# Attention scores from two float32r pieces, with scores and maxima in two row halves of the array and the causal masks on VectorE and GpSimd

**Profiler page.** How to read it: one execution, slowest core, us unless ns; L and a number is a source line. 1 busy time by engine, 2 the same in 40 slices (tenths; PEclk the granted TensorE clock), 3 DMA queues, 4 the chain that set the end, 5 groups by cost and what they waited for, 6 DMA issues and landing times. The chain is left out here.

```text
span 1996.2 us, 28066 instructions
## 1 busy us (share of the span) xinstructions
PE 1571.0 (79%) x10220; PEld 686.2 (34%) x10220; DVE 1216.1 (61%) x1973; ACT 985.7 (49%) x2143; POOL 382.9 (19%) x581
## 2 busy tenths in 40 slices
PE   2499777976896698869987699887999889941598
PEld 1144333433443343322222232222322232211598
DVE  3466555644664475857765578666777678512365
ACT  0055443543454355546765366654676566730243
POOL 3002103200320022011100131002210020004466
PEclk8599888978998798979998799988999899975799
DMA  4110120113011201211123100121011200017531
GB/s 132 72 47 28 70 99 33 44 67 97 22 51 73 83 33 67 94 56 62 74 80 125 57 33 28 70 81 40 33 43 70 82 33 12 12 56 241 181 90 52
DMA packets 66722, 135.73 MB, mean 68 GB/s; under 512 B 9786, under 2 KB 44861, under 8 KB 61645
## 3 DMA queue, kind: packets, MB, share of 16 engines
q1 hardware_dynamic: 63264, 125.55, 18.4%
q0 software_dynamic: 3328, 8.41, 1.2%
HBM read 85.95 MB, written 55.61 MB: 71 GB/s over the span
## 5 line engine op out<-in xcount | busy, mean ns | idle before, releaser
L753 DVE TENSOR_REDUCE NM<-slot 128x1 f32<-128x1024 f32 (+7 forms) x1024 | 976.1, 986 | 444.8 <-PE slot L545 333.9
L714 ACT ACTIVATE PT<-stb 128x512 f32<-128x512 f32 (+3 forms) x1792 | 879.5, 554 | 728.4 <-PE stb L638 456.6
L545 PE MATMUL slot<-KALL,QALL 96*128 96x512 bf16 (+3 forms) x1664 | 503.7, 372 | 50.5 <-DMA QALL<-q_scratch 24.1
L607 PE MATMUL OB<-PT,VG 128*32 128x512 f32 (+3 forms) x3584 | 450.8, 576 | 4.9 <-ACT PT L714 4.2
L638 PE MATMUL stb<-QALL,KALL 99*128 99x512 bf16 x1280 | 407.7, 393 | 24.9 <-PEq L289 12.1
L638 PEld LDWEIGHTS stb<-QALL,KALL 99*128 99x128 bf16 x1280 | 109.3, 99 | 347.8 <-ACT PT L714 243.2
L545 PEld LDWEIGHTS slot<-KALL,QALL 96*128 96x128 bf16 x1664 | 151.2, 102 | 205.9 <-DVE NM L753 62.6
L540 PE MATMUL slot<-KALL,QALL 96*128 96x128 bf16 x512 | 120.0, 235 | 108.9 <-DMA QALL<-q_scratch 36.7
L853 POOL TENSOR_SCALAR NMP<-NM 128x16 bf16<-128x16 f32 x64 | 13.2, 206 | 803.7 <-DVE NM L753 729.4
L632 PE MATMUL stb<-QALL,KALL 99*128 99x128 bf16 x512 | 111.6, 230 | 29.3 <-PEq L289 18.9
L540 PEld LDWEIGHTS slot<-KALL,QALL 96*128 96x128 bf16 x512 | 51.8, 101 | 216.3 <-issue 117.1
(11 more groups left out here) (116 smaller groups left out, 1133.1 us busy)
## 6 DMA issues: line engine op xcount, KB each, us to landing
KALL<-k_scratch SPq DMA_DIRECT2D x32, 576.0 KB
QALL<-q_scratch SPq DMA_DIRECT2D x96, 192.0 KB
heads_scratch<-OT SPq DMA_DIRECT2D x32, 512.0 KB, 3.7
sorted_scratch<-in_no_token SPq DMA_DIRECT2D x8, 962.5 KB
XS<-sorted_scratch SPq DMA_DIRECT2D x40, 192.5 KB, 2.4
q_scratch<-parts SPq DMA_DIRECT2D x48, 128.0 KB, 2.1
k_scratch<-parts SPq DMA_DIRECT2D x7, 768.0 KB, 3.6
NUM<-heads_scratch SPq DMA_DIRECT2D x8, 512.0 KB, 4.8
```

The lines of the kernel that those rows point to most:

```text
L545: last = nc.tensor.matmul(slot(it)[:, c:e], w, KS[g][0:MROW, j, c:e], start=True, stop=True)
L607: last = nc.tensor.matmul(OB[32 * j:32 * j + 32, off:HALF], VG[g][:, kt, j, :], PT[:, n % 2, j, off:HALF], start=(kt == 0), stop=(kt == la ...
L714: nc.scalar.activation(PT[:, n % 2, j, off:HALF], stb[:, m % 3, off:HALF], ACT.Exp, scale=SCALE).then_inc(exp_done, 1)
L753: emptied(nc.vector.tensor_reduce(NM[:, half, at:at + 1], slot(it)[:, 0:keys], AX.X, ALU.max, negate=True), it)
```

**Starting point.**

| | before |
|---|---|
| median of 3 runs | 1999.42 us (1996.1 to 2004.06) |
| profiled execution, span | 1996.2 us |
| TensorE busy | 1571.0 us, 79% |
| TensorE weight loads | 686.2 us, 34% |
| VectorE busy | 1216.1 us, 61% |
| ScalarE busy | 985.7 us, 49% |
| GpSimd busy | 382.9 us, 19% |
| DMA | 135.73 MB, mean 68 GB/s |

**Reference program.**

```python
x = x + _layernorm(_L0_attn_ref(_layernorm(x), ...))   # causal, rotary
x = x + _layernorm(_L0_ffn_ref(_layernorm(x), ...))    # full attention, then experts

attn = jnp.einsum('bhqd,bhkd->bhqk', q, k) / math.sqrt(dk)
causal = jnp.triu(jnp.full((T, T), -jnp.inf, dtype=attn.dtype), k=1)
attn = jax.nn.softmax(attn + causal, axis=-1)
scores = jnp.einsum('bhqk,bhkd->bhqd', attn, v)
...
scores = jnp.einsum('bhqd,bhkd->bhqk', q, k) / jnp.sqrt(jnp.float32(D))
attn = jax.nn.softmax(scores, axis=-1)
o = jnp.einsum('bhqk,bhkd->bhqd', attn, v)
x = x + (o @ wo + bo)
hn2 = _layernorm(x, ln2_g, ln2_b).reshape(-1, h)
idx = jnp.argmax(hn2 @ gate_w + gate_b, axis=-1)
```

**Change tried.** q and k are cut into two float32r pieces instead of three bfloat16 pieces, so that a score contracts 32 rows of products. The stack of rows is held twice: on partitions 0 to 63 (low) for the score matmuls, with the three rows of maxima behind it, and on partitions 64 to 127 (high) for the max matmuls. A score matmul and a half of a max unit (512 keys) now follow each other in TensorE's order. The matmuls that add causal masks are gone: for the maxima VectorE adds a triangle in the pass that reduces (one instruction with two operands, which also writes a bfloat16 result), and for the scores GpSimd sets the upper triangle of the four diagonal blocks of a step to zero after the exponential. Stacks are kept for two groups at a time instead of four, and each is loaded while others are in use; q and k scratch alternates between two copies. The preparation moves to the start of an iteration, its finishing to step 20, and the two inner loops over batches are unrolled. The plan of the remaining steps and pieces that only changed their indentation are left out.

```diff
-NPART = 3
+NPART = 2
 STACK = NPART * NPART * D
-MROW = 96
-KROWS = MROW + NPART
+MPART = 3
+MROW = STACK
+KROWS = MROW + MPART
+LOW, HIGH = 0, 64
+ROWS = 64
 Q_OUT = 16 * NPART * 2
...
-STACK_IN = 16 * (1 + NPART)
+STACK_IN = 16 * NPART * 2
...
-CUTS = ("sum", "0", "1", "2", "3")
+CUTS = ("sum", "0", "1")
...
+    cuts = CUTS[prep == 2:]
+    if prep:
+        at(2, ("stats", "n1"))
+        at(4, ("norm", "n1"))
...
+        r = 20
+        at(r, ("at",))
...
+        if g == 2:
+            side[g, 1] += [("load", "L", g + 1)]
+            if prep:
+                side[g, 4] = side.get((g, 4), []) + [("load", "U", g + 2)]
+        elif g == 3:
+            if prep:
+                side[g, 1] += [("load", "U", g + 2), ("load", "L", g + 1)]
+                side[g, 3] += [("vg", 0), ("vg", 1), ("vg", 2)]
+        else:
+            side[g, 1] += [("load", "U", g + 2), ("load", "L", g + 1)]
...
-    q_d = scratch("q_scratch", [NPART, D, G, 2 * HG * HALF], BF16)
-    k_d = scratch("k_scratch", [NPART, P, T], BF16)
+    q_d = scratch("q_scratch", [2, NPART, D, G, 2 * HG * HALF], F32)
+    k_d = scratch("k_scratch", [2, NPART, P, T], F32)
...
-        QALL = sb("QALL", [KROWS, G, 2, HG, HALF], BF16, att)
-        KALL = sb("KALL", [KROWS, G, HG, T], BF16, att)
-        QS, KS = [QALL[:, g] for g in range(G)], [KALL[:, g] for g in range(G)]
+        QALL = sb("QALL", [P, 2, 2, HG, HALF], F32R, att)
+        KALL = sb("KALL", [P, 2, HG, T], F32R, att)
+        TRI = sb("TRI", [P, T], F32, att)
+        JUNK = sb("JUNK", [P, 2, T], BF16, att)
+        KT1 = sb("KT1", [P, T], F32, att)
+        KT2 = sb("KT2", [P, T], F32, att)
+        kparts = sb("kparts", [P, NPART, T], F32R, att)
...
-        late_loads = [(MASKS[:], masks), (KALL[STACK:KROWS].rearrange("p g h t -> p (g h t)"), key_rows),
-                      (QALL[STACK:MROW].rearrange("p g s h t -> p (g s h t)"), key_rows[0:MROW - STACK])]
+        late_loads = [(MASKS[:], masks)]
...
-        def iteration(a=None, prep=None, prep_b=None, post=None, post_b=None, clear=False):
+        def iteration(k, a=None, prep=None, prep_b=None, post=None, post_b=None, clear=False):
+            here, ahead = (k + 1) % 2, k % 2
...
-                if piece == "1":
-                    return eng.tensor_tensor(t1[:], t1[:], out3[:, 0, :], ALU.subtract)
-                if piece == "2":
-                    return copy(out3[:, 1, :], t1[:])
-                return eng.tensor_tensor(out3[:, 2, :], t1[:], out3[:, 1, :], ALU.subtract)
+                return eng.tensor_tensor(out3[:, 1, :], t1[:], out3[:, 0, :].bitcast(F32), ALU.subtract)
...
-                    def load_stack(g):
-
-                        kv = k_d.rearrange("j (d h) t -> (j d) h t", d=D)[:, HG * g:HG * (g + 1), :]
-                        kv = kv.rearrange("r h t -> r (h t)").unsqueeze(0).to_broadcast([NPART, NPART * D, HG * T])
-                        sp.dma_start(KS[g][0:STACK].rearrange("r h t -> r (h t)"), kv).then_inc(stack_in[g], 16)
+                    def load_stack(part, n):
+
+                        g, buf = n % G, n % 2
+                        side = ahead if spread or n >= G else here
+                        base, full = (LOW, low_in[g]) if part == "L" else (HIGH, high_in[g])
+                        if n >= G or spread:
+
+                            sp.wait_ge(parts_out, Q_OUT + 16)
+                        if a and part == "L" and n >= 2:
+
+                            sp.wait_ge(exp_done, HG * per_group * (n - 1))
+                        if a and part == "U" and n >= 3:
+
+                            wait_slot_emptied(sp, ("max", n - 2, HG * NT - 1, a == 1))
                         for i in range(NPART):
-                            qv = q_d[i, :, g].unsqueeze(0).to_broadcast([NPART, D, HG * T])
-                            sp.dma_start(QS[g][i * NPART * D:(i + 1) * NPART * D].rearrange("r s h t -> r (s h t)"), qv)\
-                                .then_inc(stack_in[g], 16)
-                        ends[stack_in[g]] = STACK_IN
+                            rows_i = slice(base + i * NPART * D, base + (i + 1) * NPART * D)
+                            kv = k_d[side].rearrange("c (d h) t -> d c h t", d=D)[:, :, HG * g:HG * (g + 1), :]
+                            sp.dma_start(KALL[rows_i, buf].rearrange("r h t -> r (h t)").bitcast(F32),
+                                         kv.rearrange("d c h t -> d c (h t)")).then_inc(full, 16)
+                            qv = q_d[side, i, :, g].unsqueeze(1).to_broadcast([D, NPART, HG * T])
+                            sp.dma_start(QALL[rows_i, buf].rearrange("r s h t -> r (s h t)").bitcast(F32),
+                                         qv).then_inc(full, 16)
+                        ends[full] = STACK_IN
...
-                    def do_max(it):
+                    def do_max(it, part):
                         j, qt, keys = units(it)
-                        g, causal = it[1], it[3]
-                        if a is None:
-
-                            pe.wait_ge(s_late, 16 * len(late_loads))
-                        if g in (0, G - 1):
-
-                            pe.wait_ge(stack_in[g], STACK_IN)
-                        wait_slot_free(pe, it)
-                        w = QS[g][0:MROW, qt // 4, j, qt % 4 * P:(qt % 4 + 1) * P]
-                        at = qt * P if causal else T
-                        if causal:
-
-                            nc.tensor.matmul(slot(it)[:, at:at + P], w, KS[g][0:MROW, j, at:at + P],
-                                             start=True, stop=False)
-                            last = nc.tensor.matmul(slot(it)[:, at:at + P], idb[:], mask_q, start=False, stop=True)
-                        for c in range(0, min(at, keys), HALF):
-                            e = min(c + HALF, at)
-                            last = nc.tensor.matmul(slot(it)[:, c:e], w, KS[g][0:MROW, j, c:e], start=True, stop=True)
-                        last.then_inc(slot_full[slot_of(it) % 2], 1)
+                        g = it[1]
+                        if part * HALF >= keys:
+                            return
+                        if part == 0:
+                            if a is None or g != 1:
+
+                                pe.wait_ge(high_in[g], STACK_IN)
+                            wait_slot_free(pe, it)
+                        w = QALL[HIGH:HIGH + ROWS, g % 2, qt // 4, j, qt % 4 * P:(qt % 4 + 1) * P]
+                        c, e = part * HALF, min((part + 1) * HALF, keys)
+                        last = nc.tensor.matmul(slot(it)[:, c:e], w, KALL[HIGH:HIGH + ROWS, g % 2, j, c:e],
+                                                start=True, stop=True)
+                        if e == keys:
+                            last.then_inc(slot_full[slot_of(it) % 2], 1)
...
-                    def item(it):
-                        {"max": do_max, "turn": do_turn, "side": do_side}[it[0]](it)
+                    def item(it, part=None):
+
+                        if it[0] == "max":
+                            for c in (0, 1) if part is None else (part,):
+                                do_max(it, c)
+                        elif not part:
+                            {"turn": do_turn, "side": do_side}[it[0]](it)
 
                     def weigh(step, n):
 
-                        g, half, kt, off, _, last_kt, chunk = step
+                        g, half, kt, off, diag, last_kt, chunk = step
                         pe.wait_ge(exp_done, HG * (n + 1))
+                        if diag:
+
+                            pe.wait_ge(masked, sum(x[0][4] for x in ticks[:n + 1]))
...
+                            if g and half == 0:
+                                pe.wait_ge(low_in[g], STACK_IN)
                         for j in range(HG):
                             m = HG * n + j
                             if m >= 3:
                                 pe.wait_ge(exp_done, m - 2)
-                            o = stb[:, m % 3, :]
-                            w = KS[g][:, j, kt * P:(kt + 1) * P]
-                            if diag:
-                                nc.tensor.matmul(o[:, off:off + P], w, QS[g][:, half, j, off:off + P], start=True, stop=False)
-                                last = nc.tensor.matmul(o[:, off:off + P], idb[:], mask_k, start=False, stop=True)
-                                if off + P < HALF:
-                                    last = nc.tensor.matmul(o[:, off + P:HALF], w,
-                                                            QS[g][:, half, j, off + P:HALF], start=True, stop=True)
-                            else:
-                                last = nc.tensor.matmul(o[:, off:HALF], w, QS[g][:, half, j, off:HALF],
-                                                        start=True, stop=True)
-                            last.then_inc(st_full, 1)
-                            if j == 0 and mine:
-                                item(mine[0])
-                            if j == 2:
```

(117 more changed lines are left out.)

171 lines of the change are left out of this document (79 added, 92 removed).

**Effect.** The kernel now needs 5.9% more time.

The changed kernel is slower: 2120.54 us, median of 5 runs (2114.81 to 2149.3), against 1999.42 us before. The ratio is 1.0594, 95% interval 1.0568 to 1.0619.

What follows compares the result with a forecast made beforehand. The prediction took TensorE in attention to bound the kernel, VectorE after the change; 152 us from the second layer and 120 from the first, 272 less 12 deducted, gave 1740 us, range 1600 to 1930.

Steps and rivals of the forecast that it cites:

- If float32r keeps bfloat16's pace: Second-layer step: four float32r pairs, 0.85 us, plus the weighted sum, about 1.07, make 1.9 us of TensorE work.
- float32r at plain float32's pace: Rival: 512 columns cost about 0.85 us, a second-layer step 4.4 instead of 3.8, kernel near 2130 us; slower given 0.14.
- VectorE then sets the pace: Second layer: VectorE's 174 us plus 33 us of stalls make 207 instead of 245 us.
- The gain in the second layer, 38 us a batch: Second-layer attention: 38 us saved in each of four batches, 152 in all, with VectorE setting the pace.
- The gain in the first layer, 30 us a batch: First-layer attention: 30 of 155 us saved in each of four batches, 120 in all, with masks off TensorE.
- The lower clock: Lower granted clock once TensorE idles more: 12 us deducted, together with selects waiting behind GpSimd work and wider stack loads.

**Why the prediction was wrong.**

The spans of the two attention layers in the profiled executions, in us, put the parts side by side (four batches each):

| kernel | median | first layer | clock there | second layer |
|---|---|---|---|---|
| before | 1999 | 738 | 0.87-0.92 | 925 |
| changed | 2121 | 840 | 0.66-0.68 | 981 |
| changed, weighted sum one matmul earlier | 1979 | 810 | 0.68-0.72 | 852 |
| changed, max units whole | 1945 | 747 | 0.72-0.77 | 868 |
| before, masks moved and finishing late | 1991 | 781 | 0.82-0.84 | 859 |
| before, finishing late alone | 1905 | 715 | 0.87-0.92 | 860 |

The medians are of several runs, the spans of one execution each (2148 us for the changed kernel). The 981 us of the changed kernel are borne out by the run with the first layer's score matmuls doubled, which leaves the second layer as it was and shows 979 there; so most of the 30 us by which that execution is too long should lie in the 840.

**The main cause of the slower time is the order of the instructions, not their cost.** A max unit is the scores of 128 queries by up to 1024 keys, made a second time for the softmax maximum. The change splits a unit into two halves and issues the weighted sum of the step before between the halves of the second unit. There are only two slots (PSUM buffers) for units. A slot's turn therefore holds the maximum on VectorE (1.18 us), its release (0.19), the first half (0.39), the weighted sum (1.00), and the second half with its signal (0.57): 3.33 us, and the steps of the second layer at the full clock are 3.34 us apart, where the kernel before needed 2.83. Moving the weighted sum one score matmul earlier, with nothing else changed, brought these steps to 2.66 us and the kernel from 2121 to 1979 us; issuing the units whole, with the weighted sum left in its place, brought them to 2.92 and the kernel to 1945. Either takes away more than the whole loss of 121 us.

The two differ in the first layer. There the earlier weighted sum gave back at most 30 us and left TensorE's wait for VectorE as it was (78.8 and 79.0 us); whole units gave back up to 93 and took it to 43.8. So the turn with the weighted sum in it is shown for the second layer; how the order acts in the first, where the clock is low, is shown only by its total.

**"If float32r keeps bfloat16's pace": it does.** A 512-column float32r matmul shows 0.39 us alone where bfloat16 showed 0.395, and pairs in two row halves begin together, the next pair 0.23 us later when TensorE waits for nothing. The strongest way that was named against the forecast, float32r at plain float32's pace, came out at nearly the measured time (2130 us) but by a mechanism that did not happen: the right number was no evidence for it. Nor does its price of 0.85 us for 512 columns follow from the row that it names, where eight records, two for each of four strips that run together, take 1.07 us. The Trainium skill's page TensorE: Matmul & The Clock Gate (Part 3, "The mechanism") lets matmuls of different row groups run at once; the trace agrees, a score and a max matmul both start at 1504.33 us.

**"VectorE then sets the pace": this step failed.** The forecast took the busy time that remained on each engine and set the largest, VectorE's, as the new pace. No engine's busy time set it; a chain through two engines and two buffers did, in which TensorE's 1 us of weighted sum was counted once per slot turn. The forecast read the wait of VectorE for max tiles as TensorE's lack of time, and did not read the new order of issue against the number of slots.

**The gain in the second layer, 38 us a batch, was mis-sized and put down to the wrong part.** Some 20 us a batch are there once the order is mended (210 to 224 instead of 240 to 248 us), but the kernel before with nothing but its finishing moved to step 20 has them too: 221 to 228 us. In the kernel before, TensorE had stood 16.6 us in one such batch, 77.8 us in seven batches of both layers, waiting for GpSimd's product with the reciprocals, which waits for a transfer; the forecast did not look at this part of the diff. What float32r and the row halves add in the second layer is then 860 against 852 or 868 us: nothing to speak of, although with the earlier weighted sum the median step is 0.16 us shorter (2.67 against 2.83). The forecast compared 1.9 us of TensorE work with a mean step of 3.8, but 3.8 held stalls and slow stretches; at the full clock the step was 2.83, only 0.4 above VectorE's two maxima.

**The gain in the first layer, 30 us a batch, did not exist.** The masks were priced from a sum of modelled busy time, 120.5 us for half of them; at the full clock three such matmuls start 0.06 us apart, so 1024 of them are worth, by estimate, about 61 us (1024 times 0.06) in four batches. Against that, moving the masks in the bfloat16 kernel, beside the late finishing, cost 86 us (1991 against 1905): 66 us of it lie in the first layer, where the batches' first stacks were waited for some 44 us longer in all, the clock fell to 0.82-0.84, and TensorE waited 27.2 us for GpSimd's selects. Another 18 us passed before the first batch (117.6 against 99.1 us).

**The lower clock was named and given far too little.** The forecast deducted 12 us for it, for selects waiting on GpSimd and for wider stack loads together. In the first layer the clock went from 0.87-0.92 to 0.66-0.68, and with whole units it still was 0.72-0.77; that kernel takes 747 us there, against 715 for the late finishing alone. What brings it down is not settled. Idle time in the records is not all of it: with whole units and the masks put back as TensorE matmuls between float32r ones the records show the engine busy 98% of a first-layer batch, at 0.53 to 0.57, and a batch of 314 to 336 us. The form alone is not all of it either: with the order mended the same forms run at 0.93 to 0.97 in the second layer, and the clock fell to 0.82-0.84 with bfloat16 when, beside the late finishing, only the masks left. Doubling the score matmuls of the first layer lifted it to 0.70-0.80 and cost 64 us.

So the change holds one part that gains (finishing late, 95 us by itself) and others that together cost 216 us (2121 against 1905), of which the order of the halves is 142 to 176. Of the 40 us that whole units leave, 32 lie in the first layer (747 against 715).

**What to carry to other kernels.**

Before a matmul is split or regrouped, write down the turn of each buffer it fills: consumer, release, every instruction that stands in the engine's order before the buffer is full again; if that sum is longer than the step, the busy times do not matter. A large diff should be costed part by part, with the plain moves of side work among them: here the best part was one. A difference read from modelled busy time should be checked against the spacing of the same instructions in a timeline at the full clock.

**What the runs showed of the hardware.**

- Two kinds of matmul in turn were dear. With 64-row float32r matmuls and 128-row bfloat16 masks alternating, starts at the full clock were 0.26 and 0.16 us apart against 0.06 in the bfloat16 sequence, and a first-layer batch took 314 to 336 us against 171 to 191 before and 177 to 194 with the same units and no masks on TensorE. Whether the rows, the type or the short matmuls cost it is not shown.
- A float32r weight load of 64 rows and 128 columns shows 0.18 us at the full clock, a bfloat16 one of 99 rows 0.10. The Trainium skill, on the page TensorE: Matmul & The Clock Gate (Part 3, "The mechanism"), says that a weight load overlaps a running matmul only in another row group, though the same section also lets a load into a background weight buffer go ahead; in the kernel before the trace differs from the first and would fit the second, since matmuls over the same rows start 0.06 us apart with loads of 0.10 us each, and a load over 99 rows begins at 506.64 us together with a matmul over 128.
- The granted clock can stay near its lower level while the records show TensorE busy: 0.53 to 0.57 at 98%.
